# A transformer block on one core: the loops of all five engines written out as straight programs

**Profile.** How to read it: one execution, slowest core, us unless ns; L and a number is a source line. 1 busy time by engine, 2 the same in 40 slices (tenths; PEclk the granted TensorE clock), 3 DMA queues, 4 the chain that set the end, 5 groups by cost and what they waited for, 6 DMA issues and landing times.

```text
span 665.8 us, 13551 instructions
## 1 busy us (share of the span) xinstructions
PE 606.1 (91%) x4436; PEld 308.4 (46%) x4436; DVE 505.7 (76%) x768; ACT 383.1 (58%) x469; POOL 159.1 (24%) x340
## 2 busy tenths in 40 slices
PE   1977899999999799999989999699988899999997
PEld 1643434444444244444434444343433366666664
DVE  8857968888888588888868888678872177777774
ACT  1441056777777477777656777567768744444441
POOL 8250012231222123213212231212215311111110
PEclk9986559999999799999989999989999999999999
DMA  7398400330321303123030330300061003111001
GB/s 201 151 311 217 83 1 14 65 76 7 74 57 22 68 13 75 30 48 77 5 75 13 65 76 7 84 5 11 5 170 41 5 17 107 47 47 48 16 17 32
DMA packets 32516, 41.32 MB, mean 62 GB/s; under 512 B 6352, under 2 KB 21584, under 8 KB 32400
## 3 DMA queue, kind: packets, MB, share of 16 engines
q1 hardware_dynamic: 32464, 40.59, 25.0%
HBM read 25.10 MB, written 15.47 MB: 61 GB/s over the span
## 4 chain that ended last, share of the span: by engine, by line
PE 76%; DVE 11%; issue 5%; ACT 4%; DMA 2%; POOL 1%; SPq 1%; DVEq 0%; POOLq 0%; ACTq 0%
PE ps L788 30%; PE ps L827 22%; DVE max_parts L1092 7%; PE ps L971 5%; PE ps L973 5%; PE ps L983 5%; PE ps L811 4%; ACT probs_long L696 3%; PE ps L866 1%; PE ps L965 1%; PE ps L882 1%; DVE xn L1044 1%; DMA k_parts<-qk_split 1%; PE ps L765 1%; PE ps L796 1%
## 5 line engine op out<-in xcount | busy, mean ns | idle before, releaser
L1092 DVE TENSOR_REDUCE max_parts<-ps 128x2 f32<-128x1024 f32 (+4 forms) x320 | 350.8, 1116 | 74.5 <-PE ps L788 60.8
L696 ACT ACTIVATE probs_long<-ps 128x1024 f32<-128x1024 f32 (+2 forms) x288 | 269.1, 953 | 155.2 <-PE ps L788 153.0
L788 PE MATMUL ps<-k_ext,q_ext 62*128 62x128 f32 (+3 forms) x1152 | 155.1, 342 | 19.3 <-issue 7.1
L788 PE MATMUL ps<-q_ext,k_ext 64*128 64x512 f32 (+3 forms) x768 | 151.0, 420 | 11.7 <-DVE max_parts L1092 7.6
L601 POOL TENSOR_SCALAR_AFFINE_SELECT probs_long<-probs_long 128x256 f32<-128x256 f32 x192 | 76.7, 406 | 337.2 <-ACT probs_long L696 337.1
L827 PE MATMUL ps<-probs_long,v_ext 128*32 128x512 f32 (+3 forms) x1280 | 151.2, 545 | 0.4 <-POOL probs_long L601 0.4
L788 PEld LDWEIGHTS ps<-k_ext,q_ext 62*128 62x128 f32 x1152 | 100.2, 199 | 83.8 <-ACT probs_long L696 30.9
L788 PEld LDWEIGHTS ps<-q_ext,k_ext 64*128 64x128 f32 x768 | 68.6, 189 | 139.1 <-DVE max_parts L1092 78.3
L722 ACT ACTIVATE silu<-ps 128x512 f32<-128x512 f32 x40 | 23.9, 597 | 52.9 <-PE ps L973 52.8
L983 PEld LDWEIGHTS ps<-down_w,act 128*128 128x128 f32 x320 | 40.4, 192 | 8.5 <-issue 7.6
L983 PE MATMUL ps<-down_w,act 128*128 128x128 f32 x320 | 42.7, 277 | 0.1
(11 more groups left out here) (92 smaller groups left out, 395.6 us busy)
## 6 DMA issues: line engine op xcount, KB each, us to landing
q_ext<-q_parts SPq DMA_DIRECT2D x64, 128.0 KB, 3.5
k_ext<-k_parts SPq DMA_DIRECT2D x64, 128.0 KB, 3.8
q_parts<-qk_split SPq DMA_DIRECT2D x8, 512.0 KB, 2.7
k_parts<-qk_split SPq DMA_DIRECT2D x8, 512.0 KB, 3.5
x_all<-L_attn_X SPq DMA_DIRECT2D x8, 256.0 KB, 4.4
o_dram<-o_sb SPq DMA_DIRECT2D x64, 32.0 KB
o_in<-o_dram SPq DMA_DIRECT2D x8, 256.0 KB, 3.1
linv_in<-linv_dram SPq DMA_DIRECT2D x8, 256.0 KB, 3.4
```

The lines of the kernel that those rows point to most:

```text
L696: nc.scalar.activation(heads.rearrange("p (s r) n -> p r s n", r=PAIR), slot_banks(slot, len(pairs) * (hi - lo)) .rearrange("p r (s n) -> ...
L788: mm = nc.tensor.matmul(ps[:, to:to + hi - lo], left_of[rows, g, s, left_at * P:(left_at + 1) * P], right_of[rows, g, s, lo:hi], start=sta ...
L1092: return nc.vector.tensor_reduce(to, scores, axis=AX.X, op=ALU.max)
```

**Starting point.**

| what | before |
|---|---|
| median of 3 runs | 667.55 us (664.43 to 668.87) |
| the profiled execution's own time | 667.53 us |
| its span | 665.8 us |
| PE busy (TensorE matmul) | 606.1 us, 91% |
| DVE busy (VectorE) | 505.7 us, 76% |
| ACT busy (ScalarE) | 383.1 us, 58% |
| POOL busy (GpSimd) | 159.1 us, 24% |
| PE's share of the chain that ended last | 76% |
| "issue" in that chain | 5% |
| DMA queues of kind "instruction" | 52 packets, 0.73 MB |
| mean granted TensorE clock | 0.951 of full speed |

**Computes.**

```python
scores = einsum('bhqk,bhsk->bhqs', q, k) * scale          # q, k, v from layernorm(x)
attn = softmax(where(causal, scores, -inf), axis=-1)
x = x + einsum('hdv,bhsv->bsd', o_w, einsum('bhqs,bhsk->bhqk', attn, v))
h = layernorm(x)
coef = sum(one_hot(topk_idx, E) * topk_probs[..., None], axis=2)   # top 2 of softmax(h @ router)
expert_out = einsum('etd,edh->eth', silu(gate) * up, experts_down) # gate, up: h @ experts_*
x = x + einsum('eth,te->th', expert_out, coef) + shared_out
```

**Patch.** Every hardware loop becomes a Python loop: the same instructions in the same order, written out with constants for the loop index. Fourteen lines change, all in this way:

```diff
 # sync
-            with sp.Fori(0, B - 1) as b:
+            for b in range(0, B - 1):
                 stage2(b, False)
             stage2(B - 1, True)
...
-            with sp.Fori(0, (NC - 4) // 2) as i:
+            for i in range(0, (NC - 4) // 2):
...
 # gpsimd
-            with pool.Fori(0, B - 1) as b:
+            for b in range(0, B - 1):
                 attention(b, False)
             attention(B - 1, True)
...
 # scalar and tensor
-            with pe.Fori(0, B - 1) as b:
+            for b in range(0, B - 1):
                 attention(b, range(1, G), False)
                 attention(b + 1, (0,), False)
             attention(B - 1, range(1, G), True)
...
-            with pe.Fori(0, NC // 2 - 1) as i:
+            for i in range(0, NC // 2 - 1):
                 for par in range(2):
                     ffn(i * 2 + par, par, 2)
...
 # vector
-            with v.Fori(0, B - 1) as b:
+            for b in range(0, B - 1):
                 attention(b, False)
             attention(B - 1, True)
```

More of the change, by code:

```diff
@@ L546, in _ @@
             invert_std1(2, 0)
-            with pool.Fori(0, NC // 2 - 2) as i:
+            for i in range(0, NC // 2 - 2):
                 for par in range(2):
@@ L608, in attention @@
                                 fill_values((g + 1) % 2, 0, v_all[:, bass.ds((b + 1) * ST, ST), :])
-            with pool.Fori(0, B - 1) as b:
+            for b in range(0, B - 1):
                 attention(b, False)
             attention(B - 1, True)
-            with pool.Fori(0, NC // 2 - 1) as i:
+            for i in range(0, NC // 2 - 1):
                 for par in range(2):
@@ L653, in _ @@
             copy_xn_t(0, 0)
-            with a.Fori(0, NC // 2 - 1) as i:
+            for i in range(0, NC // 2 - 1):
                 for par in range(2):
@@ L705, in _ @@
             attention(0, (0,), False)
-            with a.Fori(0, B - 1) as b:
+            for b in range(0, B - 1):
                 attention(b, range(1, G), False)
@@ L1075, in project @@
                 split_rest(c, par)
-            with v.Fori(0, NC // 2 - 2) as i:
+            for i in range(0, NC // 2 - 2):
                 for par in range(2):
@@ L1263, in _ @@
             invert_l(B - 1, 2)
-            with v.Fori(0, NC // 2 - 1) as i:
+            for i in range(0, NC // 2 - 1):
                 ffn(i * 2 + 1, 1, i, False)
```

**Outcome.** Faster: a run takes 1.5% less time than it did.

| | before | after |
|---|---|---|
| median | 665.7 us (663.11 to 668.87, 6 runs) | 654.86 us (653.75 to 657.62, 6 runs) |
| ratio, after to before | | 0.9845, 95% interval 0.9807 to 0.9883 |
| the profiled execution's own time, its span | 667.53, 665.8 us | 657.62, 655.9 us |
| PE, DVE, ACT, POOL busy | 606.1, 505.7, 383.1, 159.1 us | 603.3, 505.2, 380.8, 159.8 us |
| PE's share of the chain, "issue" in it | 76%, 5% | 79%, 2% |

What follows compares the result with a forecast made beforehand. TensorE was taken to bound the kernel where the change acts, 91% busy with 76% of the chain of waits. The sum 667.5 - 11.6 = 655.9 us was stated as 656.5 us, range 653 to 662.

Steps and rivals of the forecast that it cites:

- both long group distances: Attention groups after 4 and 8: 32.93 and 31.39 us against 26.38, at TensorE's loop turns; 11.6 us off.
- the pause was the jump back to code that had to be brought in again: TensorE's attention loop turns: 3.75 us without a visible wait, 7.1 us at both, read as code brought in again.
- straight code would stream without pauses: Written-out programs: code was fetched in the loops' first passes without a pause, so straight code should stream too.
- The way to the other side: Sequence and expert chunk boundaries: fetch pauses of 3.75 us, four more giving about 682 us; chance of slower 0.03.
- the stall of some 10 us at 420 us: The stall at 420 to 431 us waits for a chain of transfers and stays.
- register arithmetic cost nothing on the path: Attention groups: matmuls and exponentials set the pace, so removing register arithmetic gains nothing on the path.
- 0.6 us aside: Forecast raised from 655.9 to 656.5 us, as a little may reappear as waits for VectorE or the group's loads.

Runs made afterwards that it cites:

- 1173 instructions: Kernel before with TensorE's attention loop written out, plus 400 small matmuls in every pass of its expert loop, kept a loop: 690.44 us, against 692.04 us straight.
- 1200 small matmuls: Kernel before with TensorE's attention loop written out, plus 1200 small matmuls in every pass of its expert loop, kept a loop: 765.9 us in a single run.

**Why the prediction was right, and where it was off.**

The main cause: TensorE's attention loop has a pass so long that its first instructions are no longer held when it jumps back, and bringing them in again stopped TensorE for 3.75 and 3.39 us at the two turns, with a few microseconds at half clock behind each. Written out, nothing jumps back. With this one loop of fourteen written out the kernel took 652.58 us against 664.92; with the other thirteen written out and this one a loop it took 670.88 us, with the two pauses again. That is 6 us over the kernel before: some 2.6 us of it is the slower pace told of below, and the rest came with a lower granted clock (0.938 to 0.945 in four of its five runs), whose cause stays open.

**That both long group distances were the turns of TensorE's loop, worth 11.6 us.** Right. They were 32.93 and 31.39 us before and are 26.60 and 26.74 us after. The part beyond the pauses was the slow clock, as read: the eight value products behind the first pause took 1.51 us at a granted clock of 0.50, and 0.85 us after the change.

**That the pause was the jump back to code that had to be brought in again.** It was read from an idle time with no wait behind it; the runs bore it out. Three pieces of 16 KB of code arrived in the 6 us around the first turn, where one in some 14 us is usual, and one of them began within the pause. The branch instruction at the turn lasts 3.97 us in the trace. With the loop split into three of one pass each, which keeps this branch and takes the jump back away, the branch lasts 0.07 us, the pauses are gone and the kernel took 651.99 us. (The splitting also turned the computed waits into constants; that these are not the cause is shown by TensorE's expert loop, which computes its waits and jumps back without a pause.)
**That straight code would stream without pauses.** Right for TensorE: its list of waits after the change has none of kind "issue", and the total brought in is the same 0.73 MB, as the attention loop had been brought in anew on every pass anyway. The way to the other side, four new pauses at the boundaries and some 682 us, did not come.

**That the stall of some 10 us at 420 us would stay.** Right: the exponential at its front and the first regular one behind it stood 33.96 us apart before (420.38 to 454.34 us) and 33.16 us after (411.92 to 445.08 us).

**That register arithmetic cost nothing on the path.** Right as far as it went: with TensorE's waits computed in registers the groups inside a pass came 26.38 to 26.51 us apart, and with its attention loop alone written out 26.38 to 26.42 us. What was missed is the other side: the constants cost something. In the kernel after the groups come 26.61 us apart instead of 26.40, about 2.5 us over the 12 groups, and with ScalarE's attention loop alone put back the distance is 26.40 us again. The prediction had set 0.6 us aside for such things, named VectorE and the loads for it, and had both the size and the engine wrong. Why ScalarE's constants cost more than its computed waits is not shown.

The sum: 11.56 us less at the turns and some 2.5 us more in the groups make 9.1 us; the two profiled executions differ by 9.9 us and the medians by 10.8 us. The stall near 420 us gives 0.8 us of the rest. Stretches ahead of the attention differ between executions by about a microsecond (the same exponential stood at 144.65 us before and at 145.66 us after), so the last microsecond can't be assigned. The forecast was 11.0 us less, from a start of 667.5 us that was the median of three runs (665.7 us with six). That the medians differ by nearly that much is in part luck: the cost of ScalarE's constants was not in the sum, and a microsecond or two that nothing assigns made up for it.

**What to carry to other kernels.**

Look for idle time of kind "issue" at equal places in repeated work, and for several transfers of instructions close together there: here it was a loop whose pass is too long to be held, and writing out, or splitting, that loop of that engine alone cured it. Short loops, and loops on engines off the path, are better left: written out they gained nothing here, and ScalarE's attention loop cost 0.2 us per group. The best times here, 650.94 to 652.58 us, are of kernels that kept ScalarE's loop and wrote out or split TensorE's (the kernel before took 664.92 to 666.39 us beside them).

**What the runs showed of the hardware.**

- The pause after a long jump back is 3.0 to 3.75 us, at six turns of two loops (3.75 and 3.39, 3.5 and 3.1, 3.46 and 3.01 us); the jump back in a held pass shows no idle time at all on TensorE (none at the turns with 376 and with 1173 instructions). The branch instruction itself lasts 3.3 to 4.0 us in the trace where code has to be brought in, 0.21 to 0.24 us where the pass is held, and 0.07 to 0.08 us where it does not jump.
- When code is used fast, its arrival may show even without a jump: in the last pass with 1200 small matmuls TensorE stands for 0.15 us after 453 of them, then after 256, 256 and 128 more, and 128 matmuls with their weight loads are 256 instructions, one piece of 16 KB. Elsewhere it ran through up to 965 without standing, and that these stops are the arrivals is not shown.
- TensorE's clock was at half speed after each pause of the attention loop (granted clock 0.50 from 223.80 to 228.00 us and 0.52 from 335.66 to 339.00 us, 1.00 up to the pause). The loss beyond the pause itself, 6.55 us for a pause of 3.75 us at the first turn, lies there for the most part; this is worked out from these clocks and not from a run of its own.
- A written-out program with constant waits can be slower than the same loop with waits computed in registers: 26.61 against 26.40 us per attention group, by ScalarE's attention loop alone.
